# Queries of heads 2 to 13 as seven block products for each pair of heads

## The diff under test

The queries of heads 2 to 13 are computed for two heads together: two blocks of rows by two heads, each with the depth split in halves, give Strassen's seven products (M1 to M7, each of 8 matmuls of 512 columns) where there were four blocks of 16. The four sums of the rows of x (TQ) are built once on VectorE, in heads 0 and 1; the four sums of the weights (SQ) for each pair. Products that belong together are added up in PSUM or on VectorE (QU, QV). Every step has at most one product; the banks of the jobs around are assigned anew; the last key block of even heads is taken out by VectorE. TQ lies where WO0 to WO7 were, so all of WO is asked for from head 12 on, without the steps of three between loads. The semaphores and counts of the rest follow.

```diff
@@ -34,22 +34,50 @@
     "N:7",
     "X:6 V1:7",
     "Y:6",
+    "m6 V2:7",
+    "V3:6",
+]
+STEPS_ODD = [
+    "K0:7 m5",
+    "",
+    "m1 K1:7",
+    "m2",
+    "K2:7 K3:6",
+    "m3",
+    "V0:6",
+    "N:7",
+    "X:7 V1:6",
+    "Y:7",
     "V2:7",
     "V3:6",
 ]
-STEPS_V = [
+STEPS_EVEN = [
     "K0:7",
-    "q16",
-    "",
-    "K1:6 K2:7",
-    "V0:6 K3:7",
-    "q16",
+    "K1:6",
+    "K2:7",
+    "m7",
+    "K3:7",
+    "m4",
+    "V0:6",
+    "N:7",
+    "X:7 V1:6",
+    "Y:7",
+    "m6 V2:7",
+    "V3:6",
+]
+STEPS_12 = [
+    "K0:7",
+    "K1:6",
+    "K2:7",
+    "m7",
+    "K3:7",
+    "m4",
     "",
     "N:7",
-    "X:6 V1:7",
-    "Y:6",
-    "V2:7",
-    "V3:6",
+    "X:7",
+    "",
+    "Y:7",
+    "",
 ]
 STEPS_N = [
     "K0:7 q1 q4",
...
+def key_on_dve(job):
+
+    return job[0] == "K" and job[2] == 3 and job[1] in range(2, 13, 2)
...
-    for s, line in enumerate(STEPS_0 if h == 0 else STEPS_V if h < 12 else STEPS_N if h < 15 else []):
+    table = STEPS_0 if h == 0 else STEPS_12 if h == 12 else [] if h == 15 else \
+        STEPS_N if h > 12 else STEPS_ODD if h % 2 else STEPS_EVEN
+    for s, line in enumerate(table):
         for word in line.split():
+            if word[0] == "m":
+                pair = h + 1 if h % 2 else h + 2 if word == "m6" else h
+                put(s, ("M", pair, int(word[1])), 6, 0, 8)
+                continue
...
+    TQ = [at(f"TQ{i + 1}", 4096, BF16, o_wolo + 8192 * i) for i in range(4)]
+    SQ = [at(f"SQ{i + 1}", 1024, BF16, o_bc + 2048 * i) for i in range(4)]
+    QU = at("QU", 512, F32, o_ot + 26624)
+    QV = [at("QVa", 512, F32, o_ot + 28672), at("QVb", 512, F32, o_ot + 30720)]
...
+        if job[0] == "M":
+            return (s_m, m_act(job[1])) if job[2] == 5 else (v_m, m_dve(job[1], job[2]))
+        if key_on_dve(job):
+            return v_m, dve_count(job)
+        if job[0] == "K":
+            return s_k, keys_on_act(job[1], job[2])
         if job[0] == "V":
             return (s_v if value_on_act(job[1], job[2]) else v_v), values_taken(job[1], job[2])
         return EVICTED[job[0]], count(job)
+
+    def queries_ready(h):
+
+        if h in PLAIN:
+            return v_q, count(("Q", h, 1))
+        return v_m, (m_dve(h, 3) if h % 2 == 0 else m_dve(h - 1, 4))
+
+    def weights_done(h):
+
+        if h in PLAIN:
+            return t_q, count(("Q", h, 1))
+        return t_m, (m_ended(h, 2) if h % 2 == 0 else m_ended(h - 1, 4))
+
+    def q_raw(h, half):
+        return WQ[h % 3][:, 1024 * half:1024 * half + 1024]
...
-        e.wait_ge(v_latt, 16)
-        e.dma_start(out=OUTB[:, :], in_=A(outb_d, 0, [[0, 128], [1, 2048]])).then_inc(d_outb, 16)
...
+        e.wait_ge(t_m, m_ended(12, 4))
+        e.dma_start(out=OUTB[:, :], in_=A(outb_d, 0, [[0, 128], [1, 2048]])).then_inc(d_outb, 16)
...
-                e.wait_ge(t_q, count(("Q", h - 3, 1)))
+                if h == 15:
+                    e.wait_ge(t_v, count(("V", 3, 15)))
+                    e.wait_ge(t_av, 144)
+                    load_wo(8, 14)
+                e.wait_ge(*weights_done(h - 3))
+                if h - 3 not in PLAIN:
+                    e.wait_ge(v_sq, 4 * ((h - 3) // 2))
             e.dma_start(out=WQ[h % 3][:, :], in_=wq_d.ap()[h, :, :]).then_inc(d_wq[h % 3], 16)
             if h >= 2:
                 e.wait_ge(t_k, count(("K", h - 2, 3)))
@@ -716,13 +810,10 @@
                 if g >= 2:
                     e.wait_ge(t_v, count(("V", g - 2, 15)))
                 e.dma_start(out=WV[g % 2][:, :], in_=wv_d.ap()[g, :, :]).then_inc(d_wv[g % 2], 16)
-            if 4 <= h < 8:
-                load_wo(2 * (h - 4), 2 * (h - 4) + 2)
-        e.wait_ge(t_v, count(("V", 3, 15)))
-        for c in range(8, 16):
-            if c >= 14:
-                e.wait_ge(t_q, count(("Q", c - 1, 1)))
-            e.wait_ge(t_av, 144 + 3 * (c - 8))
+        e.wait_ge(t_m, m_ended(12, 4))
+        load_wo(0, 8)
+        for c in range(14, 16):
+            e.wait_ge(*weights_done(c - 1))
             load_wo(c, c + 1)
...
+            elif kind == "M":
+                _, n, i = job
+                if i == 5:
+                    return
+                done = m_dve(n, i)
+                e.wait_ge(t_m, m_ended(n, i))
+                lo, up = (WROPE[:, n:n + 1], WQBG[:, n:n + 1]), (WROPE[:, n + 1:n + 2], WQBG[:, n + 1:n + 2])
+                qlo, qup = QB[n % 2], QB[(n + 1) % 2]
+                if i == 6:
+                    e.tensor_copy(QU[:, :], bank(b)).then_inc(v_m, 1)
+                elif i == 1:
+                    e.wait_ge(v_m, m_dve(n, 6))
+                    e.tensor_add(QU[:, :], bank(b), QU[:, :]).then_inc(v_m, 1)
+                    e.wait_ge(s_m, m_act(n))
+                    e.wait_ge(v_m, done - 1)
+                    e.scalar_tensor_tensor(QV[0][:, :], QU[:, :], lo[0], QV[0][:, :], Op.mult,
+                                           Op.add).then_inc(v_m, 1)
+                elif i == 2:
+                    e.tensor_scalar(qlo[:, 0:512], bank(b), lo[0], lo[1], Op.mult, Op.add).then_inc(v_m, 1)
+                elif i == 3:
+                    e.wait_ge(v_m, m_dve(n, 1))
+                    e.scalar_tensor_tensor(qlo[:, 512:1024], bank(b), lo[0], QV[0][:, :], Op.mult,
+                                           Op.add).then_inc(v_m, 1)
+                elif i == 7:
+                    e.tensor_add(bank(b), bank(b), QU[:, :]).then_inc(v_m, 1)
+                    e.wait_ge(v_m, done - 1)
+                    e.scalar_tensor_tensor(qup[:, 512:1024], bank(b), up[0], QV[1][:, :], Op.mult,
+                                           Op.add).then_inc(v_m, 1)
+                elif i == 4:
+                    e.tensor_scalar(qup[:, 0:512], bank(b), up[0], up[1], Op.mult, Op.add).then_inc(v_m, 1)
+                if i in (3, 4):
+                    q = qlo if i == 3 else qup
+                    e.wait_ge(v_m, done)
+                    e.tensor_mul(QSQ[:, :], q[:, :], q[:, :]).then_inc(v_qsq, 1)
             elif kind == "K":
                 _, h, tb = job
                 if tb == 3:
-                    e.wait_ge(s_k, count(job))
+                    if key_on_dve(job):
+                        e.wait_ge(t_k, count(job))
+                        e.tensor_copy(KB[h % 2][:, 1536:2048], bank(b)).then_inc(v_m, 1)
+                        e.wait_ge(*evicted(("K", h, 2)))
+                    e.wait_ge(*evicted(job))
                     e.tensor_mul(KSQ[:, :], KB[h % 2][:, :], KB[h % 2][:, :]).then_inc(v_ksq, 1)
...
+        def x_block(half, qb, c):
+            return A(XQT, (8 * half + c) * 1024 + 512 * qb, [[16384, 128], [1024, 2], [1, 512]])
+
+        def t_piece(t, c):
+            return A(TQ[t - 1], c * 512, [[4096, 128], [512, 2], [1, 512]])
+
+        def query_t(t, j):
+
+            c = 2 * j
+            if t == 1:
+                a, b = x_block(0, 1, c), x_block(0, 0, c)
+            elif t == 2:
+                e.wait_ge(v_tb, j + 1)
+                a, b = x_block(1, 1, c), t_piece(1, c)
+            elif t == 3:
+                a, b = x_block(1, 1, c), x_block(0, 1, c)
+            else:
+                e.wait_ge(v_tb, 4 + j + 1)
+                a, b = x_block(1, 0, c), t_piece(2, c)
+            e.tensor_tensor(t_piece(t, c), a, b, Op.subtract).then_inc(v_tb, 1)
+
+        def query_s(n, i):
+
+            made = 4 * (n // 2 - 1)
+            if i == 1:
+                for h in (n, n + 1):
+                    e.wait_ge(d_wq[h % 3], 16 * (h // 3 + 1))
+                if n > 2:
+                    e.wait_ge(t_m, m_ended(n - 2, 5))
+                e.tensor_tensor(SQ[0][:, :], q_raw(n + 1, 0), q_raw(n + 1, 1), Op.add).then_inc(v_sq, 1)
+            elif i == 2:
+                e.wait_ge(v_sq, made + 1)
+                e.tensor_tensor(SQ[1][:, :], SQ[0][:, :], q_raw(n, 0), Op.subtract).then_inc(v_sq, 1)
+            elif i == 3:
+                if n > 2:
+                    e.wait_ge(t_m, m_ended(n - 2, 7))
+                e.tensor_tensor(SQ[2][:, :], q_raw(n, 0), q_raw(n + 1, 0), Op.subtract).then_inc(v_sq, 1)
+            else:
+                e.wait_ge(v_sq, made + 2)
+                e.tensor_tensor(SQ[3][:, :], q_raw(n, 1), SQ[1][:, :], Op.subtract).then_inc(v_sq, 1)
+
+        FIRST_T = {(0, s): [(1 + s // 4, s % 4)] for s in range(8)}
+        FIRST_T.update({(1, 2 + s): [(3 + s // 4, s % 4)] for s in range(8)})
+        MAKE_S = {(0, 8): [(2, 1)], (0, 9): [(2, 2)], (0, 11): [(2, 3)], (1, 0): [(2, 4)]}
+        for n in range(4, 14, 2):
+            MAKE_S.update({(n - 2, 6): [(n, 1)], (n - 2, 8): [(n, 2)], (n - 2, 9): [(n, 3)], (n - 2, 11): [(n, 4)]})
+
+        e.wait_ge(v_latt, 16)
+        e.wait_ge(t_lat, 16)
+        e.wait_ge(t_ss, 4)
+        e.wait_ge(t_bc, 4)
         mask(0)
         for h in range(16):
             for s in range(12):
                 gs = h * 12 + s
+                for t, j in FIRST_T.get((h, s), ()):
+                    query_t(t, j)
+                for n, i in MAKE_S.get((h, s), ()):
```

(81 more changed lines are left out.)

## What the kernel has to compute

```python
def rmsnorm(x, w):
    return x * jax.lax.rsqrt(jnp.mean(x * x, axis=-1, keepdims=True) + EPS) * w
lat = rmsnorm(x @ wkv_a_w.T, norm_w)
kv = lat @ wkv_b_w.T
q = (x @ wq_w.T + wq_b).reshape(B, S, H, DH)
q = jnp.concatenate([q[..., :DN], apply_rope(q[..., DN:], freqs[:H])], axis=-1)
k, v = jnp.split(kv, 2, axis=-1)
...
k = jnp.concatenate([k[..., :DN], apply_rope(k[..., DN:], freqs[:H])], axis=-1)
scores = jnp.einsum('bqhd,bkhd->bhqk', q, k) * scale
scores = jnp.where(mask, scores, jnp.float32(-jnp.inf))
attn = jax.nn.softmax(scores, axis=-1)
o = jnp.einsum('bhqk,bkhd->bqhd', attn, v).reshape(B, S, H * DH)
attention = o @ out_w.T + out_b
...
x = x + attention(layernorm(x))
x = x + down(silu(gate(layernorm(x))) * up(layernorm(x)))   # gate, up, down: weights rounded to fp8, scaled
```

## The kernel as it stood

| what | value |
|---|---|
| time, median of 3 runs | 1483.52 us (1483.14 to 1485.32) |
| the profiled execution's own time | 1487.21 us |
| its span, slowest core (cores 1478.1 to 1485.6) | 1485.6 us |
| TensorE (PE) busy | 1429.9 us, 96% |
| VectorE (DVE) busy | 1028.7 us, 69% |
| ScalarE (ACT) busy | 400.3 us, 27% |
| PE in one head of the stage, 363.5 to 386.6 us | 22.74 of 23.10 us |
| DVE and ACT in the same head | 10.88 and 14.42 us |

### Its profile

The page is one execution under the profiler, slowest core; times in us unless marked ns, Lnnn a source line. Parts: engine busy times, 40 slices in busy tenths (PEclk is TensorE's granted clock), DMA queues, the critical chain, the costliest instruction groups (busy, mean ns, idle before and its releaser), DMA issues.

```text
span 1485.6 us, 26675 instructions; the slowest of 8 cores (1478.1 to 1485.6 us)
## 1 busy us (share of the span) xinstructions
PE 1429.9 (96%) x9337; PEld 834.1 (56%) x9458; DVE 1028.7 (69%) x1626; ACT 400.3 (27%) x536; POOL 103.1 (7%) x202
## 2 busy tenths in 40 slices
PE   3999999999998999999999999999999999999998
PEld 2644555555554544444444444444444488888887
DVE  5835444544445587878787878787877788686866
ACT  3763666656655200111111111111112100000000
POOL 1110010000000010100000000000000100000000
PEclk9999999999999999999999999999999999999999
DMA  9973556322374594754444444444445497868622
GB/s 285 297 124 61 84 81 95 47 37 44 47 87 83 167 208 149 101 46 46 46 45 43 43 43 43 43 43 44 44 44 46 42 103 91 136 74 136 78 80 86
DMA packets 87729, 127.87 MB, mean 86 GB/s; under 512 B 46064, under 2 KB 65840, under 8 KB 82992
## 3 DMA queue, kind: packets, MB, share of 16 engines
q0 software_dynamic: 21312, 58.73, 39.8%
q1 hardware_dynamic: 66288, 67.42, 16.1%
HBM read 233.08 MB, written 16.78 MB: 168 GB/s over the span
## 4 chain that ended last, share of the span: by engine, by line
PE 91%; DMA 4%; DVE 2%; issue 2%; ACT 0%; POOL 0%; SPq 0%; DVEq 0%; ACTq 0%; POOLq 0%
PE PS L1742 37%; PE PS L1841 19%; PE PS L1549 7%; PE PS L1735 7%; PE PS L1628 4%; PE PS L1604 4%; PE PS L1568 3%; PE PS L1558 3%; PE PS L1513 3%; DMA OT<-ONa 2%; DMA WST<-wkva 1%; PE PS L1577 1%; DMA X<-xq 1%; PE PS L1591 0%; PE PS L1487 0%
## 5 line engine op out<-in xcount | busy, mean ns | idle before, releaser
L1361 ACT ACTIVATE P<-PS,NEGB 128x1024 bf16<-128x1024 f32 x192 | 170.0, 900 | 123.7 <-PE PS L1604 113.4
L1742 PE MATMUL PS<-X2T,W 128*128 128x512 bf16 x754 | 180.0, 379 | 1.6 <-DVE RES L961 0.9
L1742 PEld LDWEIGHTS PS<-X2T,W 128*128 128x128 fp8e4 x768 | 75.0, 98 | 92.0 <-issue 1.8
L1549 PE MATMUL PS<-XQT,WQ 128*128 128x512 bf16 x509 | 116.2, 379 | 0.7 <-DVE NEGB L863 0.5
L1441 ACT ACTIVATE SIL<-CG,CF 128x512 bf16<-128x512 f32 x72 | 51.8, 721 | 195.5 <-DVE CG L1219 143.5
L1735 PE MATMUL PS<-WO,OT 128*128 128x512 bf16 x470 | 103.2, 379 | 0.5
L1742 PE MATMUL PS<-T,W 128*128 128x512 bf16 x375 | 89.7, 379 | 2.3 <-DVE U L1215 1.9
L1841 PE MATMUL PS<-T,FUSE 128*128 128x256 bf16 x768 | 91.7, 273 | 0.0
L1841 PE MATMUL PS<-RW,FUSE 128*128 128x256 fp8e4 x768 | 91.0, 273 | 0.0
L1742 PE MATMUL PS<-X2T,WSa 128*128 128x512 bf16 (+2 forms) x385 | 90.2, 375 | 0.4
L1742 PE MATMUL PS<-X2T,WSb 128*128 128x512 bf16 x376 | 90.0, 379 | 0.4
(11 more groups left out here) (197 smaller groups left out, 2432.0 us busy)
## 6 DMA issues: line engine op xcount, KB each, us to landing
W<-gu POOLq DMA_DIRECT2D x48, 512.0 KB, 8.1
RW<-dn POOLq DMA_DIRECT2D x48, 256.0 KB, 7.6
WQ<-wq POOLq DMA_DIRECT2D x16, 512.0 KB, 6.7
X<-xo SPq DMA_DIRECT2D x8, 1024.0 KB, 9.5
WO<-wo POOLq DMA_DIRECT2D x16, 512.0 KB, 10.9
RES<-xq SPq DMA_DIRECT2D x8, 1024.0 KB, 6.0
res_scr<-RES SPq DMA_DIRECT2D x8, 1024.0 KB, 4.5
RB<-res_scr SPq DMA_DIRECT2D x16, 512.0 KB, 10.4
```

Source lines behind the costliest of these rows:

```text
L1361: e.activation(p_ap(gs, off, w), A(PS, (gs % 2) * 1024 + off, [[4096, 128], [512, 2], [1, w]]), AFT.Exp, bias=NEGB[:, h % 2:h % 2 + 1], sc ...
L1549: mm = e.matmul(bank(b), WQ[h % 3][:, c * 128:(c + 1) * 128], xh_block(c, qb), start=(c == 0), stop=(c == 15))
L1742: mm = e.matmul(bank(ffn_bank(u, which), lo, hi), weights[:, c * 128:(c + 1) * 128], moving(c)[:, lo:hi], start=(first and c == 0), stop=( ...
```

## On the chip

Run time went up by 1.9%.

The changed kernel takes 1513.32 us (median of 4 runs, 1511.05 to 1515.2) against 1484.38 us before (4 runs, 1483.14 to 1485.32): a ratio of 1.0193, with a 95% interval of 1.0181 to 1.0206. It is 29 us slower. The profiled execution's slowest core has a span of 1512.5 us (before 1485.6), the others 1503.1 to 1512.0 us.

A forecast was written before the change was run, and what follows sets the result against it. The prediction took TensorE to set the pace in the head stage: 10.4 us saved plus 4 us of gaps against 9.6 and 3 us of waits, near zero, then about 4 us lost at the stage's end: 1487 us, 1473 to 1502.

The forecast's parts named there:

- The saving, 48 matmuls at 0.216 us or 10.4 us: Head stage, TensorE: each pair of heads saves 8 of 64 matmuls, so six pairs save 10.4 us.
- The wait of the second last value block: Odd heads: that block sits behind Y in bank 7, so TensorE stands about 1.6 us, 9.6 us in six.
- The six pairs come out near zero: Head stage: 10.4 us saved and perhaps 4 us of gaps, against new bank waits of 9.6 and 3 us.
- 0.5 us per pair for M2 and M3: M3 behind the key block VectorE takes out, M2 waiting for M1's evictions: estimated 0.5 us per pair, 3 us.
- small gaps that close: Head stage: the empty step ahead of N and the last value block's wait may give back 4 us, an estimate.
- The added VectorE work fits into its idle time: Head stage: VectorE has slack beside TensorE in heads of about 23 us, so its added work fits there.
- The late loads of WO: End of head stage: one queue from about 410 us, 5.3 us per load; WO4 to WO7 up to 19 us late.
- the 4 us that the prediction gave to this stretch: End of head stage: about 4 us more than the slowest core loses there before, with loads and turning DMAs late.
- The way to a faster kernel that the prediction named: Loads in time, turning DMAs no later: most saved matmuls remain, about 1476 us; chance of faster 0.36.

## Looking back

### Why the prediction was wrong

The prediction was 1487 us, at most 1502, with a chance of 0.50 for slower; measured were 1513.32 us. The direction that it leaned to held, the size did not. The main cause of the outcome is that the new tables of jobs put short products, value blocks and key blocks in places where TensorE, which works in program order, stands until VectorE has finished something: heads 0 to 12 grew from 277.5 to 299.5 us, though 10.4 us of matmuls had gone, since a pair of heads holds 5.1 us of new waits against 1.73 us saved. With the same products, sums and loads, but other places and banks for the jobs around them and one changed order on VectorE, those heads took 277.9 us and the kernel 1494.36 us. The smaller cause is that all of WO is loaded late: that alone made the kernel before 5.6 us slower.

- **The saving, 48 matmuls at 0.216 us or 10.4 us: right.** TensorE's weight loads fell by 48, and a product of 8 matmuls takes 1.72 to 1.77 us from its start to the start of what follows in the trace after, half of a block's 3.45 us before. The Trainium skill, "TensorE: Matmul & The Clock Gate", section "Wait — 56ns, not 53.3ns?", gives 215.7 ns from start to start at 512 columns and full clock; this trace agrees, with 1.72 / 8 = 0.215 us.

- **The wait of the second last value block, which stands behind Y in one bank and so waits for the bound NEGB, 1.6 us in each of six odd heads: right.** It measured 1.66 us by starts, and with the old banks for X, Y and V1 alone the kernel fell by 10.1 us to 1503.25 us. Head 0 has a seventh such wait, of M6 behind Y (1.6 us), that the prediction did not see.

- **"The six pairs come out near zero": this step failed.** A pair went from 46.26 to 49.54 us. Against the saving the prediction set the wait behind Y and 0.5 us per pair for M2 and M3, gave back 4 us in all for small gaps that close, and put every other wait at nothing: 2.1 us of waits in a pair, where the trace has 5.1. By the starts of the matmuls in one middle pair (work subtracted, 0.216 us per matmul of 512 columns) the waits are these:

| where TensorE stands, one pair | us | counted ahead |
|---|---|---|
| value block behind Y, for NEGB | 1.66 | 1.6 |
| first value products of the odd head (step 1), for ONb | 0.85 | no |
| step 5 of the even head, behind M4, for ONa | 0.71 | no |
| M3 behind the key block that VectorE takes out | 0.67 | with M2, 0.5 |
| M2 behind M1's evictions | 0.40 | with M3 |
| M1 for ScalarE's two evictions of M5; V0 for M3's; step 1 of the even head | 0.26 + 0.28 + 0.27 | no |
| sum | 5.10 | 2.1 |

 Against 5.1 us stand 1.73 us of saved matmuls and two gaps of 0.27 us ahead of N, which did close (3.2 us in six pairs, where 4 were counted). That is 2.8 us of loss by this list; the pair measured 3.3, so 0.5 us is not on it. M2 and M3 together took 1.07 us and not 0.5. The waits for ON, 0.85 and 0.71 us, were overlooked: before, a block of 16 matmuls (3.45 us) stood ahead of each place where the value products need the last finished head to be normalised; now an empty step, a key block (0.86 us) or a product (1.73 us) stands there. The timeline after shows one such place:

```profile
313.66 0.39 PE L1844 MATMUL PS<-VBb,P 128*128 128x129 bf16 x4
...
313.71 0.17 DVE L1007 RECIPROCAL RL<-PS 128x2 f32<-128x2 f32 x1 [1.43 <-PE PS L1844]
313.99 0.61 DVE L1011 TENSOR_SCALAR ONb<-PS,RL 128x128 bf16<-128x128 f32 x2
...
314.74 0.39 PE L1844 MATMUL PS<-VBb,P 128*128 128x129 bf16 x4 [0.69 <-DVE ONb L1011]
```

 VectorE is not busy here (its row says that it waited 1.43 us for TensorE); the latency of reciprocal and scaling, 0.89 us from the start of the one to the end of the other, is no longer covered by matmuls.

- **The added VectorE work fits into its idle time: right as far as load goes.** With the weight sums of all later pairs cut to 32 of 1024 columns, 2.05 us less work per pair, the time stayed at 1513.01 us; with all of the added work but other places for the jobs a pair took 46.31 us, as before the change (46.26). What counts is not how much VectorE does but which of its results TensorE needs next.

- **The late loads of WO: the direction right, the mechanism half.** The prediction priced a load at 5.3 us from the page's mean over the whole span and had WO4 to WO7 up to 19 us late for matmuls near 470 us. The first matmul that reads WO started at 478.8 us before, so that even at its own price they would have been some 11 us late. And the price was too high. DMA view after, 430 to 520 us, core 1 (queue with packets, MB and share of 16 engines; issues with KB and us to landing):

```profile
q0 software_dynamic: 2592, 9.05, 60.5%
...
WO<-wo POOLq DMA_DIRECT2D x16, 512.0 KB, 26.0
...
OT<-ONb SPq DMA_TRANSPOSE x4, 17.9
OT<-ONa SPq DMA_TRANSPOSE x4, 13.8
```

 0.605 x 90 us / 9.05 MB is 6.0 us per MB, 3.2 us per load and not 5.3. (The mean over the span holds the loads of the other stages, which cost more.) The last load is issued at 470.4 us, the first matmul that reads WO starts at 503.6 us, and none waits for a load. What the burst costs is the turning DMAs: those of ONa land after a median of 13.8 us, where it was 3.6 us from 410 to 500 us before (core 4). Waits of core 1 after, 438 to 530 us:

```profile
DVE ONa L1011 <- DMA OT<-ONa: 11.3, 2, 7.0
...
PE PS L1844 <- DVE ONa L1011: 5.2, 4, 2.0
```

 The Trainium skill, "DMA: Bandwidth & Descriptors", section "Issuing engines are not separate DMA queues", says that transfers of all issuing engines run on the same 16 DMA engines and interleave; the trace agrees, since these DMAs come from SyncE's queue and the loads from GpSimd's. The kernel before with the late loads alone took 5.6 us more, near the 4 us that the prediction gave to this stretch.

- **The sum.** On the slowest cores of the two profiled executions 1.5 us of the loss lie ahead of head 0, 22.0 in heads 0 to 12, 2.8 from there to the first X2T and 0.7 behind it: 26.9 us, the whole difference of their spans. The 5.6 us that the late loads cost alone can't be added to the 22, since the slowest core before had paid a part already (86.01 us in that stretch, where core 7 took 77.76). The way to a faster kernel that the prediction named, 1476 us if the loads land in time and the turning DMAs no later than before, failed twice: the loads came in time, the turning DMAs did not, and the waits of heads 0 to 12 had taken the saving already.

Left open: which part of the waits in the kernel with other places went by the places of the jobs and which by VectorE's order, since both were changed at once; what of its 1494.36 us is above the 1489.98 us of the kernel before with late loads; and whether the loads, asked for late but spaced, would spare the turning DMAs, which was not tried.

### What to carry to other kernels

When TensorE works in program order and is busy 98% of a stage, a long block is also the cover for another engine's latency. Before cutting it, list for each job what must be done by the time it starts (the job before it in its bank, the eviction, the normalised output) and ask which matmuls stand between; a saving of 1.73 us per pair was lost three times over in places of 0.3 to 1.7 us. A bank is free when the whole chain of the job before it is done, here a chain of seven small VectorE steps, so what goes behind it should come late.

### What the runs showed of the hardware that was not expected

The cost of a transfer in one queue is not one number. Over the whole span the queue's packets took 0.372 x 1512.5 us / 58.73 MB = 9.6 us per MB, in the burst of WO 6.0 us per MB. Most of that is not the burst: in the kernel before, from 215 to 310 us, where the same queue holds spaced loads of WO, WQ, WK and WV (core 4), it moved 5.37 MB at 40.6% of 16 engines, 0.406 x 95 us / 5.37 MB = 7.2 us per MB.

The granted clock fell after TensorE had stood behind a late turning DMA. Timeline after, core 1:

```profile
487.28 0.59 PE L1820 MATMUL PS<-QBa,KBa 128*128 128x512 bf16 x2
487.71 3.62 PE L1743 MATMUL PS<-XQT,WQ 128*128 128x512 bf16 x16
493.36 0.41 PE L1844 MATMUL PS<-VBb,P 128*128 128x129 bf16 x4 [2.03 <-DVE ONa L1011]
495.29 0.59 PE L1844 MATMUL PS<-VBb,P 128*128 128x129 bf16 x4 [1.52 <-DVE ONa L1011]
495.68 1.06 PE L1820 MATMUL PS<-QBa,KBa 128*128 128x512 bf16 x2
496.53 1.07 PE L1844 MATMUL PS<-VBb,P 128*128 128x129 bf16 x8
```

Two matmuls of 512 columns took 0.43 us to the start of the next group at 487.28 us, and 0.85 us from 495.68 us on: the lower of the two clocks, 1.2 GHz instead of 2.4, until about 500.5 us. The kernel before shows the same on its slowest core, core 4:

```profile
448.44 0.39 PE L1628 MATMUL PS<-VBb,P 128*128 128x129 bf16 x4 [3.34 <-DVE ONa L882]
450.37 0.59 PE L1628 MATMUL PS<-VBb,P 128*128 128x129 bf16 x4 [1.54 <-DVE ONa L882]
450.75 1.06 PE L1604 MATMUL PS<-QBb,KBb 128*128 128x512 bf16 x2
451.61 1.07 PE L1628 MATMUL PS<-VBb,P 128*128 128x129 bf16 x8
```

Windows of core 1 after (length; PE, PEld, DVE, ACT, POOL busy with counts; PEclk, the granted clock; DMA share; GB/s):

```profile
460.00:480.00 20.00, 17.80 (x160) 10.62 (x161) 9.28 (x33) 10.94 (x14) 0.53 (x1) 1.00 1.08 182
480.00:500.00 20.00, 16.32 (x121) 9.26 (x120) 7.34 (x22) 8.89 (x12) 0.00 (x0) 0.84 1.09 183
500.00:525.00 25.00, 22.35 (x169) 13.25 (x168) 11.93 (x44) 12.55 (x15) 0.00 (x0) 0.85 0.34 118
```

From 480 to 500 us all eight cores after have a mean granted clock of 0.83 to 0.91; from 500 to 525 us cores 1, 3 and 7 have 0.85 to 0.86, and the other five 0.99 or 1.00. That the late DMAs are the only cause is not shown: before, cores 1, 3 and 6 had 0.91 from 460 to 480 us without a wait of VectorE for a turning DMA.
